# A decoder layer as a software pipeline over batches: the steps of a pass in a new order, the query projections in two halves

## What was changed

The steps of a pass stand in a new order. Beside the self attention: the line projection `gl` goes from ahead of slot 0 to behind it; `lines`, `out2`, `proj`, `outer`, `moment` 0, `norm2`, `x2t`, `gate` each go one slot later; `norms` goes from slot 2 to slot 5, behind the step `norm2` 1; `keys` 0 and `sums` no longer share slot 8: the keys go to slot 7; `keys` 1 goes from slot 9 to the tail, behind `vals` 0. The query projections, four groups, are done two in the tail (`queries` 1) and two in the next pass behind the first cross scores (`queries` 2). `vals` 1 goes from behind cross slot 0 to behind cross slot 1. The wait of the first cross scores on ScalarE's reads leaves out the last one of the pass before. The computation is the same.

```diff
--- before.py
+++ after.py
@@ -76,22 +76,24 @@
     steps = []
 
 
-    beside_next = {0: [("lines", 0)], 1: [("lines", 1)], 2: [("lines", 2), ("norms", 0)], 4: [("proj", 0), ("take_proj", 0)],
-                   5: [("proj", 1), ("take_proj", 1)], 6: [("outer", 0)], 7: [("outer", 1), ("stage", 0)],
-                   8: [("moment", 0), ("take_moment", 0)]}
-
-
-    beside_self = {0: [("out2", 0)], 1: [("out2", 1)], 2: [("out2", 2)], 3: [("out2", 3), ("norm2", 0)], 4: [("norm2", 1)],
-                   6: [("x2t", 0)], 7: [("gate", 0), ("choose", 0)]}
-
-
-    own = {8: [("keys", 0), ("sums", 0)], 9: [("turn_out", 0), ("keys", 1)]}
+    beside_next = {0: [("gl", 0), ("take_gl", 0)], 1: [("lines", 0)], 2: [("lines", 1)], 3: [("lines", 2)],
+                   5: [("norms", 0), ("proj", 0), ("take_proj", 0)], 6: [("proj", 1), ("take_proj", 1)],
+                   7: [("outer", 0)], 8: [("outer", 1), ("stage", 0)], 9: [("moment", 0), ("take_moment", 0)]}
+
+
+    beside_self = {1: [("out2", 0)], 2: [("out2", 1)], 3: [("out2", 2)], 4: [("out2", 3), ("norm2", 0)],
+                   5: [("norm2", 1)], 7: [("x2t", 0)], 8: [("gate", 0), ("choose", 0)]}
+
+
+    own = {7: [("keys", 0)], 8: [("sums", 0)], 9: [("turn_out", 0)]}
     if cross_part:
         for n in range(CROSS_SLOTS):
             steps.append(("cross", n))
             if n == 0:
+                steps.append(("queries", 2))
+            steps.append(("attend", n))
+            if n == 1:
                 steps += [("vals", 1), ("take_vals", 0)]
-            steps.append(("attend", n))
     if not self_part:
         steps += [("xs", 0), ("xs", 1)] + [("out2", q) for q in range(4)]
         steps += [("norm2", 0), ("up", 0), ("norm2", 1), ("x2t", 0), ("gate", 0), ("choose", 0), ("up", 1), ("xs", 2),
@@ -100,8 +102,6 @@
             steps += [("up", b), ("down", b - 2)] + [("xs", b + 1)] * (b + 1 < B - 1) + [("hidden", b)]
         return steps + [("down", B - 2), ("down", B - 1), ("place", 2)]
     steps += [("turn_heads", w) for w in range(4)]
-    if next_part:
-        steps += [("gl", 0), ("take_gl", 0)]
     for n in range(SELF_SLOTS):
         steps.append(("self", n))
         if cross_part:
@@ -109,9 +109,9 @@
         steps += [k for k in own.get(n, []) if cross_part or k[0] != "keys"]
         if next_part:
             steps += beside_next.get(n, [])
-    tail = [("vproj", 0), ("outputs", 0), ("choose", 1), ("take_v", 0), ("out", 0), ("vals", 0), ("norm1", 0), ("place", 0),
+    tail = [("vproj", 0), ("outputs", 0), ("choose", 1), ("take_v", 0), ("out", 0), ("vals", 0), ("keys", 1), ("norm1", 0), ("place", 0),
             ("queries", 0), ("moment", 1), ("take_moment", 1), ("queries", 1), ("place", 1), ("place", 2)]
-    steps += [k for k in tail if (cross_part if k[0] in ("choose", "place") else
+    steps += [k for k in tail if (cross_part if k[0] in ("choose", "place", "keys") else
                                   next_part if k[0] in ("vproj", "take_v", "moment", "take_moment") else True)]
     return steps
 
@@ -156,7 +156,7 @@
             (d if n else a).extend([("v", 2 * n), ("v", 2 * n + 1)])
         elif name == "queries":
             if n:
-                a += [("q", c) for c in range(4)]
+                a += [("q", 2 * n - 2), ("q", 2 * n - 1)]
             else:
                 d.append(("x1t",))
         elif name == "out2" and n == 0:
@@ -676,9 +676,10 @@
                                               x1[:, j, k * P:(k + 1) * P], ident)
                     mm.then_inc(d_ready, 1)
 
-                def queries():
-                    vec_took("x1t")
-                    for n in range(4):
+                def queries(half):
+                    if half == 0:
+                        vec_took("x1t")
+                    for n in (2 * half, 2 * half + 1):
                         o = a_free("q", n)
                         for c in range(2):
                             for k in range(2):
@@ -691,7 +692,7 @@
 
 
                     if p == 0:
-                        pe.wait_ge(a_done, u.a + RA)
+                        pe.wait_ge(a_done, u.a - 1 + RA)
                     o = a_free("s", 2 * p), a_free("s", 2 * p + 1)
                     for j in range(TT):
                         for m in range(2):
@@ -842,7 +843,7 @@
                     elif name == "vals":
                         vals(n)
                     elif name == "queries":
-                        (queries if n else turn_x1)()
+                        queries(n - 1) if n else turn_x1()
                     elif name == "cross":
                         if u.s is None and n < len(WARM):
                             keep_warm(n)
@@ -985,7 +986,7 @@
                         for f in range(2):
                             nc.scalar.copy(v2[:, 0, f * 512:(f + 1) * 512], ready("v", f)[:, :]).then_inc(a_done, 1)
                     elif name == "queries" and n:
-                        for c in range(4):
+                        for c in (2 * n - 2, 2 * n - 1):
                             nc.scalar.copy(qt[:, 2 * c:2 * c + 2, :].rearrange("p c t -> p (c t)"),
                                            ready("q", c)[:, :]).then_inc(a_done, 1)
                     elif name == "cross":
```

## What the kernel has to compute

```python
# self attention
w1, w2, r1, r2 = ...                              # (B, T, H, 4) projections of x
write_lines, read_lines = exterior(w1, w2), exterior(r1, r2)   # 6 numbers each, divided by their norm
Jw = write_lines @ J6
M_causal = cumsum(Jw[..., :, None] * Jw[..., None, :], axis=tokens)
bias = abs(einsum(einsum(read_lines, M_causal), Jw)) * bias_scale
attn = softmax(where(causal, q @ k.T * scale + bias, -inf)); out = attn @ v
x1 = layernorm(x + out @ Wout.T + bout)
# cross attention
q, k, v = x1 @ w_q, *split(ctx @ w_kv)            # 16 heads of 64
x2 = layernorm(x1 + (softmax(q @ k.T / 8) @ v) @ w_out + b_out)
# experts: top 4 of 32 by softmax(x2 @ gate_w.T), capacity 256 each, and a shared expert
x3 = layernorm(x2 + routed(x2) + shared(x2))
```

## The kernel as it stood

| | before |
|---|---|
| median of 3 runs | 1055.81 us (1054.74 to 1057.22) |
| the profiled execution's own time | 1053.32 us |
| its span | 1051.4 us |
| TensorE matmul busy | 899.7 us (86%) |
| VectorE busy | 659.7 us (63%) |
| ScalarE busy | 446.2 us (42%) |
| GpSimd busy | 309.3 us (29%) |
| chain that ended last | PE 53%, POOL 16%, DVE 15%, issue 7%, ACT 5%, DMA 3% |
| mean granted TensorE clock | 0.955 |

### One profiled run, no edit

How to read it: one execution, slowest core, us unless ns; L and a number is a source line. 1 busy time by engine, 2 the same in 40 slices (tenths; PEclk the granted TensorE clock), 3 DMA queues, 4 the chain that set the end, 5 groups by cost and what they waited for, 6 DMA issues and landing times.

```text
span 1051.4 us, 18507 instructions
## 1 busy us (share of the span) xinstructions
PE 899.7 (86%) x6447; PEld 641.0 (61%) x6447; DVE 659.7 (63%) x2131; ACT 446.2 (42%) x1477; POOL 309.3 (29%) x298
## 2 busy tenths in 40 slices
PE   4798998999889999989998999899989977999700
PEld 2556675667566666756675667566766666888600
DVE  4565876587658666776676667666754844233267
ACT  0272655256435643563456445535662510233200
POOL 1440022333032404140504060406004105477701
PEclk9979999999999999999999999999999989999855
DMA  9970000100020002000200010001001034789373
GB/s 262 381 283 21 16 2 1 59 19 2 1 76 2 2 2 76 2 1 2 76 2 1 21 56 2 1 11 56 1 2 41 1 126 117 227 284 299 108 288 115
DMA packets 51384, 79.93 MB, mean 76 GB/s; under 512 B 7696, under 2 KB 40016, under 8 KB 51296
## 3 DMA queue, kind: packets, MB, share of 16 engines
q1 hardware_dynamic: 40800, 53.55, 16.0%
q0 software_dynamic: 8192, 16.82, 4.5%
q10 hardware_dynamic: 2304, 8.39, 2.2%
HBM read 43.05 MB, written 35.72 MB: 75 GB/s over the span
## 4 chain that ended last, share of the span: by engine, by line
PE 53%; POOL 16%; DVE 15%; issue 7%; ACT 5%; DMA 3%; DVEq 0%; ACTq 0%; POOLq 0%; SPq 0%
POOL rn L1065 7%; PE bank L699 7%; POOL by_token L1118 6%; PE bank L685 5%; PE bank L743 5%; PE bank L714 4%; PE bank L585 4%; PE bank L652 4%; PE bank L754 3%; PE bank L569 3%; PE bank L618 2%; DVE abnl L1296 2%; ACT prpt L958 2%; PE bank L539 2%; DVE nm L1351 2%
## 5 line engine op out<-in xcount | busy, mean ns | idle before, releaser
L1065 POOL TENSOR_TENSOR rn<-ss,powers 128x64 f32<-128x64 f32 x8 | 84.6, 10576 | 248.6 <-DVE ss L1256 248.6
L958 ACT ACTIVATE prpt<-bank,nm 128x256 f32<-128x256 f32 x256 | 117.7, 472 | 89.6 <-DVE nm L1351 89.6
L949 ACT ACTIVATE prpt<-abnl,nm 128x128 f32<-128x128 f32 (+1 forms) x256 | 113.3, 444 | 35.8 <-DVE nm L1296 35.8
L1351 DVE TENSOR_REDUCE nm<-bank 128x2 f32<-128x512 f32 x128 | 82.3, 684 | 62.1 <-PE bank L699 61.4
L1296 DVE CUSTOM_DVE_ANT_0 abnl<-abnl,bank,nsgn 128x128 f32<-128x128 f32 (+1 forms) x256 | 91.5, 410 | 0.3
L969 ACT ACTIVATE abnl<-bank 128x384 f32<-128x384 f32 x128 | 55.6, 486 | 72.3 <-PE bank L589 71.2
L699 PE MATMUL bank<-kt,abnl 64*128 64x256 f32 x512 | 72.6, 401 | 12.9 <-ACT prpt L958 8.1
L1507 DVE COPY prpt<-bank 128x512 f32<-128x512 f32 x128 | 81.7, 679 | 0.0
L603 PE MATMUL bank<-cst,prpt 128*128 128x128 f32 x384 | 58.4, 284 | 17.7 <-DVE stage L1136 14.4
L714 PE MATMUL bank<-cst,prpt 128*128 128x128 f32 x512 | 71.7, 280 | 0.9
L699 PEld LDWEIGHTS bank<-kt,abnl 64*128 64x128 f32 x512 | 45.2, 186 | 42.6 <-ACT prpt L958 31.4
(11 more groups left out here) (204 smaller groups left out, 1787.2 us busy)
## 6 DMA issues: line engine op xcount, KB each, us to landing
slots<-zero SPq DMA_DIRECT2D x16, 512.0 KB, 5.9
by_token<-zero SPq DMA_DIRECT2D x16, 512.0 KB, 5.6
prpt<-wgu SPq DMA_DIRECT2D x32, 256.0 KB, 3.2
stage<-wdn SPq DMA_DIRECT2D x32, 128.0 KB, 3.5
abnl<-slots SPq DMA_DIRECT2D x16, 256.0 KB, 3.8
wall_s<-slots SPq DMA_DIRECT2D x16, 256.0 KB, 4.6
prpt<-by_token ACTq DMA_DIRECT2D x8, 512.0 KB, 5.2
ct<-ctxT SPq DMA_DIRECT2D x16, 192.0 KB
```

Source lines behind the costliest of these rows:

```text
L949: ins = nc.scalar.activation(pr[:, h % RING, cols], nl[:, h % RING, cols], ACT.Exp, bias=nm[:, h % RING, j:j + 1], scale=-1.0, accum_out=r ...
L958: ins = nc.scalar.activation(pr[:, h % RING, j * T:(j + 1) * T], o[:, j * T:(j + 1) * T], ACT.Exp, bias=nm2[:, h % RING, j:j + 1], scale=1 ...
L1065: pool.tensor_tensor(rn[:, :], ss[:, :], powers[:, :], ALU.pow).then_inc(lines_done, 1)
L1351: nc.vector.tensor_reduce(nm2[:, h % RING, :], bank[u.a_bank("s", h)][:, :].rearrange("p (j t) -> p j t", j=TT), X, ALU.max, negate=True). ...
```

## Timing with the edit

New time over old: 0.9845, so faster.

The changed kernel takes 1040.08 us (median of 4 runs, 1036.92 to 1042.0) against 1055.76 us (1054.74 to 1057.22): a ratio of 0.9845, with a 95% interval of 0.9814 to 0.9877, so 15.7 us less. The profiled execution of the changed kernel is the longest of its four (1042.0 us), and that of the kernel before is shorter than the others (1053.32 us). Their spans are 1040.1 and 1051.4 us, so the two traces differ by 11.3 us only.

What follows compares the result with a forecast made beforehand. TensorE was taken to bound the kernel, with gaps and the clock after the largest to be won. 22 + 15 + 5 - 12 = 30 us less gave 1026 us, range 1014 to 1041.

Steps and rivals of the forecast that it cites:

- The main cause: GpSimd's queue, middle passes: short power first removes 2.4 us TensorE wait and 1.3 us lost clock; 3.7 us each, 22 us.
- three slots pass before the long power is needed: GpSimd's queue, middle pass: with the short power first, three slots pass before the long one is needed.
- The end of a middle pass: Pass end, seven passes: moved keys win 5 us, new idle of 1.7 us each gives 12 us back.
- a 0.7 us gap: Pass end: the 2.79 us of keys move to where TensorE waited 0.7 us for x1; 5 us over seven passes.
- 1.7 us of new idle: Pass end: keys no longer cover turning the sums, first moment's reads precede outputs; 12 us back over seven passes.
- The start of the cross attention: Cross attention's start: split queries and moved value projection cover waits of 0.7 and 1.2 us; 1.9 us in eight passes, 15 us.
- the value projection would cover the slot behind the second cross scores: Cross attention's start: the value projection covers the next slot, within the 1.9 us a pass.
- The strongest case on the other side: Each pass's end: TensorE stops 4 to 5 us, clock falls, VectorE waits for the later power; about 1062 us; slower 0.05.

## Review

### Why the prediction was right on the direction and on half of the size

The prediction was 1026 us, 30 us less, with a range of 1014 to 1041 us; measured were 1040.08 us, 15.7 us less (ratio 0.9845, 0.9814 to 0.9877), at the range's upper edge. The direction and the main cause were right; one term of the sum was not there at all, and one loss was not in the sum.

**The main cause: the order of two powers in GpSimd's queue.** Before, a 10.6 us power for the next batch stood in front of a 0.7 us power that layer norm 2 was waiting for. VectorE runs its list in order, so it stood for 3.2 us, took the first projection late and TensorE waited 2.4 us in each of six middle passes; in the five later ones the granted clock then was 0.88 or 0.89 over the next 15 us. The prediction counted 3.7 us for each, 22 us. With this single move made in the old kernel it took 1032.04 us, 23.4 us less than before (ratio 0.9786, 0.9757 to 0.9815), and a middle pass fell from 102.1 to 98.1 us, 4.0 us where 3.7 us were counted. With this single move taken out of the changed kernel it took 1066.77 us, slower than the old kernel (1.0097, 1.0065 to 1.013). By its longer passes, 103.0 us against 98.7 us, that run lost 4.4 us in each of six. Everything else in the change, as it stood, cost more than it gave. The newly filled slots gave a little that was in no term: two waits in the self attention, 0.6 and 0.3 us, went with the whole change, for two new ones of 0.3 us, and stayed with the single move. In the second middle pass the whole change gained 4.9 us in the self attention, the single move 4.2 us in all. The prediction also held that three slots pass before the long power is needed. It was two: the power ended at 270.65 us and was read at 270.99 us, so it was in time with 0.3 us to spare.

**The end of a middle pass: right in the sum, and two of three waits.** The prediction held that keys moved behind layer norm 1 would fill a 0.7 us gap, and that 1.7 us of new idle would come because they no longer cover the turned sums and because the first moment's reads stand ahead of the outputs: 1.0 us lost. On equal work that stretch went from 15.8 to 16.9 us, 1.1 us lost. The two waits of the 1.7 us are there by name in the changed kernel: 0.8 us of the turned sums for VectorE's `y`, 0.7 us of the output projection for `oht`. A third was not foreseen: the moved keys themselves wait 0.8 us for ScalarE's copy of the first value projection. So the gap of 0.7 us was moved rather than filled, and that the sum came out all the same is in part luck.

**The start of the cross attention: wrong, 15 us counted, none gained.** The failed step is that the value projection would cover the slot behind the second cross scores. In the changed kernel it stands behind the turned probabilities of that slot, not ahead of them. It needs a PSUM bank that VectorE must first empty of a turned tile, and VectorE is at two row maxima. So TensorE went from waiting 0.7 and 1.2 us to a slower second half of the queries (3.90 us instead of 3.45 us) and waits of 1.0 and 0.3 us, and the start takes 14.69 us where it took 14.61 us. With the queries in one piece again, and the value projection in its old place, the kernel took 1033.55 us, no slower. With the queries in two halves and the value projection ahead of the turned probabilities it took 1029.29 us, and a middle pass 97.4 us instead of 98.7 us. Even then the start gained 1.1 us a pass, not 1.9: the second half of the queries still took 3.90 us, and 0.3 us of wait for the exponentials was left.

**The pass without a next batch: not in the sum, 9.4 us lost.** All passes share one order. The fillers for slot 0 (the next batch's line projection) and for the gap between turned sums and outputs (its moment and value projection) do not exist in the pass that has no next batch, and the output projection and the keys that stood there before had been moved away. TensorE was busy for 2.08 of 3.80 us, then the granted clock was 0.50 over the next 6.8 us, which is the lower of its two levels, 1.2 instead of 2.4 GHz; eight matmuls took 3.41 us that take 1.92 us at the upper one. The Trainium skill, "TensorE: Matmul & The Clock Gate", section "What's actually happening", calls the array's default state throttled and says that activity releases it, with these two levels; the trace agrees, 0.50 and 1.00. The same happened in the tail, where the output and value projections took 2.98 and 3.48 us instead of 1.99 and 2.83 us. With this one pass put back in the old order the kernel took 1032.74 us, 7.3 us less, with a granted clock of 1.00 there. By its trace 7.5 of the 9.4 us came back. About 5 us of them are the clock itself, an estimate from 43.15 us at a granted clock of 0.92 and 15.20 us at 0.89; the rest are the waits. The other 1.9 us lie mostly at the last cross attention's start, which takes 19.3 us instead of 17.6 us. Some matmuls without a use stand there to keep the clock up in gaps. The last start was 3.0 us longer than a middle one before and is 4.6 us longer now, which fits query matmuls that fill one of these gaps now, so that the others only cost time.

**The strongest case on the other side** put the idle time and the falling clock at the end of every pass, and had VectorE wait for the power that now starts later. Idle time with a falling clock did come, but in the one pass that has no filler; the middle pass looked at kept a clock of 1.00 at its end through waits of 0.7 and 0.8 us, and VectorE waited for the long power in no middle pass.

By the traces: 20.4 us gained in six middle passes, 0.9 us ahead of them, 9.4 us given back in one pass and 0.5 us behind it make 11.3 us; the median of the runs is 15.7 us less. The range, 1014 to 1041 us, held with 1 us to spare and in part by luck: without the 15 us of the start and with 9.4 us lost in one pass, only some 6 us of the predicted 30 us would be left. The self attention of the middle passes gave more than was counted, up to 4.9 us for 3.7 us, and the medians lie 4.4 us further apart than the two profiled executions.

What stays open is why the run with the queries in one piece needed another 1.7 us less in the pass without a next batch, beyond the 1.7 us at the last start. It had a granted clock of 0.87 from 727 to 740 us there, and no run here separates how far the clock falls from the edit. No run joined the value projection one step up with the last self attention in its old order either, so what the two repairs give together is not shown.

### What to carry to other kernels

When an engine with long operations serves two users, look at what stands in its queue in front of the short one that somebody waits for: here one moved step was worth 23 us of 1055, and the other moved steps together cost time. When one order of steps serves several kinds of passes, check it in the kind that lacks some of the steps, since the fillers go missing there and the clock can fall on top of the wait. When a step is to fill a gap, read on which side of the wait it stands in each engine's list, and which buffer it must have free: one place further up was worth 1.2 us a pass.

### What the runs showed of the hardware

- The same 2.4 us wait was followed by a fallen clock in the later middle passes of the kernel before and not in the first: the 15 us behind it show a granted clock of 1.00 in the first, 0.88 in the second and 0.89 in the others, of which the third and fourth stand here (length, busy times, granted clock, DMA share, GB/s). So the clock that such a gap costs cannot be read from one pass alone.

```profile
165.10:180.00 14.90, 13.92 (x129) 9.16 (x131) 11.13 (x53) 8.44 (x31) 0.93 (x2) 1.00 0.01 2
368.00:383.00 15.00, 13.48 (x111) 7.85 (x113) 10.36 (x53) 8.44 (x31) 0.55 (x1) 0.89 0.01 2
471.00:486.00 15.00, 14.05 (x117) 8.35 (x117) 10.43 (x50) 8.44 (x31) 0.94 (x2) 0.89 0.01 2
```

- The beginning differs between executions by as much as a term of this study. In one execution each of four kernels with the same steps up to that point, the first power of layer norm 1 began between 85.99 and 90.93 us. GpSimd's timeline has it for the kernel with one pass put back in the old order:

```profile
85.99 0.69 POOL L1080 TENSOR_TENSOR rv<-va,powers 128x2 f32<-128x2 f32 x1 [6.83 <-DVE va L1334]
```

and for the changed kernel:

```profile
90.93 0.70 POOL L1074 TENSOR_TENSOR rv<-va,powers 128x2 f32<-128x2 f32 x1 [6.82 <-DVE va L1328]
```

So the distance from pass to pass told these kernels apart better than their medians of four or five runs did.
